# A recurrence with two feed-forward layers on one core: the first layer pipelined by chunks, its experts begun at step 74 instead of 207

## The chip, the cores and the metric

The kernel runs on one core of a Trainium2 chip. Five engines work side by side, each on its own queue in program order: TensorE (PE; its weight loads are PEld), VectorE (DVE), ScalarE (ACT), GpSimd (POOL) and SyncE (SP), which issues the DMAs. They meet only at semaphores: an instruction that waits holds up everything behind it on its engine. The metric is the time of one execution in device microseconds; the profile's span runs from the first to the last instruction.

## What is computed

Two layers, each x + s(xn) * silu(ffn(xn)) with xn the layer-normed x. B = 4 sequences, T = 512 tokens, D = 128, float32 throughout. Cut to what matters:

```
# layer 0: a recurrence over 512 steps, and a small attention plus a mixture of 8 experts
px = xn @ W_state.T + b_state ;  g = sigmoid(xn @ W_gate.T + b_gate)
for t in range(512):  state = tanh(px[:, t] + state) ;  s[:, t] = g[:, t] * state
hn = layernorm(xn) ;  q, k, v = split(hn @ in_proj.T + b)          # 16 heads of 8
attn: for each token t, causal softmax over the 4 sequences (index s), not over t
x1 = xn + attn @ out_proj.T + b ;  hn2 = layernorm(x1)
rp = softmax(hn2 @ router.T) ;  gates = top-2 of 8 experts
f = x1 + sum_e gates[e] * (gelu(hn2 @ w1[e]) @ w2[e])              # 128 -> 256 -> 128, all 8 computed
x = x + s * silu(f)
# layer 1: attention over the 16 heads of each token, and one chosen expert per sequence
qkv = xn @ w_qkv + b ;  k += positions ;  s = (softmax(q k^T / 8) v) @ w_out + b   # heads of 64
sel = argmax(policy(xn[:, -1])) ;  f = xn + 0.3 * (gelu(xn @ W1[sel] + b1) @ W2[sel] + b2) @ Wo ...
x = x + s * silu(f)
```

## The kernel before

Work is staged by chunks: CH = 4 chunks of 128 tokens, each of the four sequences. The backbone of layer 0 is the **chain**, one step per token: DVE adds `px[:, t] + state` for the four sequences (128 x 4 numbers, line L1329, result in PSUM bank 0), ACT takes the tanh (L906) into `state`, and so on, 512 times. Everything else of layer 0 is fitted between the steps. The order is written out by hand:

- On DVE a generator `side()` lists the other work in order. After each chain add it is run until a budget `FREE_US` = 0.3 us is spent; `until(t)` holds a piece back until step t. On ACT `side(t)` places pieces at fixed steps (`XNT_STEP`, `ATTT_STEP`, ...). A piece may begin with a wait on a semaphore, and the chain's next add or tanh stands behind that wait.
- `px` is made by PE (`proj_px`, L545), evacuated with its bias by ACT (L848) to SBUF, and read from there by the chain.
- **Front**: layer norm of each chunk (statistics on DVE L985/L989/L993, the power -0.5 on POOL in `deviation` L401, the normalisation on DVE L1019), transposes on PE (L528), the projections `heads` (PE L557, evacuated by DVE L1092), products of q and k on POOL (`qk_products`, L428), scores and softmax on DVE and ACT (L1102 to L1125, exp L878), products with v on POOL (`pv_products`, L439), their sums on DVE (`att_values`, L1133), output projection (`proj`, PE L551), x1 (`attention_sum`, DVE L1158), second norm, router (`router`, `logits`), and the choice of two experts (L1238 to L1277) for all four chunks at once.
- **Experts**: 32 pairs of chunk and expert, each `hidden(i)` (PE L626, two products of 512 columns into banks 1 to 4), gelu in four pieces of 256 columns (ACT L892), `mix_out(i)` (PE L636, eight products of 128 columns), and four accumulations on DVE (L1297). Expert i's gelu begins at step `MOE_STEP + MOE_PERIOD * i` = 207 + 9 i, its accumulation `MOE_LAG` = 20 steps later. A float32 product shows as two MATMUL rows in the trace, so `hidden` has 4 and `mix_out` 16.
- When a chunk's experts are summed, `prep(c)` gates and adds the chunk's states and takes the norm for layer 1.
- **Layer 1** works by UNITS = 8 units of 256 tokens with PE nearly always busy: projections (L678, L695), scores (L722), transposed probabilities (L732), values (L751), output (L762). Its PSUM tiles are spread over all eight banks (`RING`, `S`, `TR`, `O`, `PR`).

## Time and profile before

| | us |
|---|---|
| median of 3 runs | 535.36 (533.54 to 535.75) |
| profiled execution, device time | 536.42 |
| its span | 534.5 (so 1.92 lie outside the span) |
| busy: PE / PEld / DVE / ACT / POOL | 395.8 / 299.6 / 313.6 / 225.6 / 130.8 |
| first tanh of the chain begins | 12.8 |
| last tanh of the chain begins | 270.7 |

How to read it: the span has two parts of about equal length. Up to 270.7 the chain sets the time, 512 steps one after another, and its length is 512 times the mean step, 0.504 us. After it layer 1 sets the time, with PE busy for most of it. Shares over the whole span mix the two, so the stages are read apart.

### The profile page before, as it was taken

Reading aid. Unit: us, or ns where it says so; the run is one execution under the profiler, and the core shown is the slowest. Engines: PE = TensorE matmul, PEld = TensorE weight load, DVE = VectorE, ACT = ScalarE, POOL = GpSimd, SP = SyncE. Lnnn points to the kernel's source line nnn. Section 1 sums busy time; section 2 is a strip of 40 time slices with the busy share of each in tenths; the row PEclk is TensorE's granted clock in tenths of the full one; section 3 lists DMA queues with packets and bytes.
Section 4 is the critical chain, followed back from the end, with each engine's and each line's share of the span. In section 5 each row is a group of like instructions: output and inputs, shape, how many; then the busy total and the mean of one; then the engine's idle time right before and its main releaser. Section 6 shows DMA issues by size and latency. Waiting matters only on the chain.

```text
span 534.5 us, 13300 instructions
## 1 busy us (share of the span) xinstructions
PE 395.8 (74%) x5284; PEld 299.6 (56%) x5284; DVE 313.6 (59%) x1110; ACT 225.6 (42%) x910; POOL 130.8 (24%) x180
## 2 busy tenths in 40 slices
PE   3563024837699998999667088889899989899955
PEld 1231014733575665666455034777787968687855
DVE  2898888887466687877776107526345353436320
ACT  2533344433866666666531051424252615162412
POOL 3582653052000000010010002214161315131341
PEclk9786555555799999999969579899999999899979
DMA  7800000000000000000000720454553718062600
GB/s 234 344 1 0 1 0 1 1 0 0 2 1 1 1 1 1 2 2 1 2 0 13 164 62 1 101 61 108 65 130 52 150 29 153 14 147 58 127 13 11
DMA packets 44048, 27.45 MB, mean 51 GB/s; under 512 B 35410, under 2 KB 40530, under 8 KB 43474
## 3 DMA queue, kind: packets, MB, share of 16 engines
q1 hardware_dynamic: 43986, 26.60, 21.9%
q8 instruction: 41, 0.67, 0.5%
q14 instruction: 21, 0.17, 0.1%
HBM read 17.16 MB, written 9.44 MB: 50 GB/s over the span
## 4 chain that ended last, share of the span: by engine, by line
PE 42%; DVE 34%; ACT 13%; issue 6%; DMA 2%; SPq 2%; POOL 0%; DVEq 0%; ACTq 0%; POOLq 0%
DVE bank L1329 14%; PE bank L678 11%; PE bank L751 6%; ACT state L906 6%; DVE x L1297 6%; PE bank L762 6%; PE bank L695 5%; ACT heads_words L892 4%; PE bank L732 3%; PE bank L722 3%; PE bank L797 2%; DVE z_tok L1019 2%; DVE heads_words L1092 2%; PE bank L528 1%; PE bank L551 1%
## 5 line engine op out<-in xcount | busy, mean ns | idle before, releaser
L906 ACT ACTIVATE state<-bank 128x4 f32<-128x4 f32 x512 | 91.1, 178 | 121.2 <-DVE bank L1329 120.7
L1329 DVE TENSOR_TENSOR bank<-px,state 128x4 f32<-128x4 f32 x511 | 105.9, 207 | 53.0 <-ACT state L906 45.4
L636 PEld LDWEIGHTS bank<-w,heads_words 128*128 128x128 f32 x512 | 61.6, 196 | 36.6 <-ACT heads_words L892 35.1
L636 PE MATMUL bank<-w,heads_words 128*128 128x128 f32 x512 | 66.5, 284 | 13.5 <-ACT heads_words L892 12.2
L678 PEld LDWEIGHTS bank<-xn2T,w_qkv 128*64 128x64 f32 x1024 | 59.5, 143 | 9.2 <-DVE xn_tok L1390 8.9
L678 PE MATMUL bank<-xn2T,w_qkv 128*64 128x128 f32 x1024 | 61.4, 284 | 3.5 <-DVE xn_tok L1390 3.5
L626 PE MATMUL bank<-hnT,w 128*128 128x512 f32 x128 | 63.3, 620 | 0.3 <-issue 0.3
L919 ACT ACTIVATE heads_words<-bank,bqk 128x128 f32<-128x128 f32 x128 | 36.6, 368 | 42.5 <-PE bank L678 42.5
L493 POOL TENSOR_TENSOR sums_words<-sums_words,own_token 128x512 f32<-128x512 f32 x32 | 34.0, 1095 | 80.7 <-DVE sums_words L1381 80.7
L1365 DVE TENSOR_REDUCE sums_words<-bank 128x128 f32<-128x512 f32 x32 | 20.2, 683 | 57.1 <-PE bank L722 57.1
L401 POOL TENSOR_TENSOR rstd<-var,exps 128x4 f32<-128x4 f32 x12 | 12.2, 1019 | 154.3 <-DVE var L993 154.3
L892 ACT ACTIVATE heads_words<-bank 128x256 f32<-128x256 f32 x128 | 48.6, 380 | 0.4 <-PE bank L626 0.2
L1297 DVE SCALAR_TENSOR_TENSOR x<-bank,gates,x 128x128 f32<-128x128 f32 x128 | 44.3, 346 | 0.0
L762 PE MATMUL bank<-w_out,z_tok 64*64 64x128 f32 x1024 | 33.1, 276 | 4.9 <-issue 3.7
L1350 DVE TENSOR_TENSOR heads_words<-bank,early_words 128x512 f32<-128x512 f32 x32 | 22.1, 690 | 24.8 <-PE bank L678 24.8
L751 PE MATMUL bank<-sums_words,w 64*64 64x64 f32 x1024 | 34.5, 224 | 1.7 <-ACT sums_words L939 1.7
L751 PEld LDWEIGHTS bank<-sums_words,w 64*64 64x64 f32 x1024 | 31.1, 137 | 6.3 <-ACT sums_words L939 3.6
L502 POOL TENSOR_TENSOR hnT<-hnT,x 128x128 f32<-128x128 f32 x16 | 10.5, 654 | 95.4 <-DVE hnT L1396 95.4
L762 PEld LDWEIGHTS bank<-w_out,z_tok 64*64 64x64 f32 x1024 | 30.3, 137 | 6.2 <-issue 4.9
L626 PEld LDWEIGHTS bank<-hnT,w 128*128 128x128 f32 x128 | 23.3, 202 | 17.9 <-issue 13.9
L959 ACT ACTIVATE sums_words<-sums_words 128x512 f32<-128x512 f32 x8 | 5.0, 630 | 61.8 <-DVE sums_words L1373 61.8
L695 PE MATMUL bank<-w_qkv,xn2T 128*128 128x512 f32 x64 | 29.5, 603 | 0.8 <-issue 0.8
(136 smaller groups left out, 549.1 us busy)
## 6 DMA issues: line engine op xcount, KB each, us to landing
v_by_token<-xn_tok SPq DMA_DIRECT2D x16, 512.0 KB, 5.2
w<-v_by_token SPq DMA_DIRECT2D x64, 128.0 KB, 4.0
w<-in_w SPq DMA_DIRECT2D x2, 1024.0 KB, 8.5
w_qkv<-in_w_qkv SPq DMA_DIRECT2D x1, 1536.0 KB
ew<-in_experts SPq DMA_DIRECT2D x4, 257.5 KB, 3.1
x_tok<-in_x SPq DMA_DIRECT2D x4, 256.0 KB, 4.9
w_out<-in_w_out SPq DMA_DIRECT2D x1, 1024.0 KB
out_x<-hnT SPq DMA_DIRECT2D x8, 128.0 KB, 1.8
```

The costliest lines, as they stand in the source:

```text
L493: nc.gpsimd.tensor_tensor(pex[:, j, r].rearrange("p n (a g t) -> p (n a g) t", a=2, t=TB), sc1[:, j, r].rearrange("p n g -> p (n g)").unsq ...
L626: pe.matmul(bank[1 + n % 4][:], w1[:, (e * F + f * P):(e * F + (f + 1) * P)], h2T[:, c].rearrange("p b t -> p (b t)"), start=True, stop=Tr ...
L636: mm = pe.matmul(bank[5 + i % 2][:, b * D:(b + 1) * D], hg[:, (FT * i + f) % 4, b * P:(b + 1) * P], w2[:, e, f, :], start=(f == 0 and b == ...
L678: mm = pe.matmul(RING[use % 4][j * HD1:(j + 1) * HD1, n * P:(n + 1) * P], w_qkv[:, part, h * HD1:(h + 1) * HD1], xc(u, j), start=(n == 0), ...
L695: pe.matmul(RING[n][:], xc(u, j), w_qkv[:, 2, half * 512:(half + 1) * 512], start=True, stop=True).then_inc(v_ready, 1)
L751: mm = pe.matmul(O[r][top][j * HD1:(j + 1) * HD1, (2 * n + c) * COLS:(2 * n + c + 1) * COLS], vb[u % 2][rows, i, :], ptT[rows, j, n, c * C ...
L762: mm = pe.matmul(PR[j][top * 64:(top + 1) * 64, 0:D], onT[rows, h, top * 64:(top + 1) * 64], w_out[rows, h, :], start=(h == 0), stop=(h == ...
L892: o = nc.scalar.activation(hg[:, n % 4, cols], bank[1 + n % 4][:, cols], ACT.Gelu)
L906: nc.scalar.activation(state[:, t // P, :, t % P], bank[0][:, 0:B], ACT.Tanh).then_inc(chain_state, 1)
L919: q = nc.scalar.activation(qT[:, :, h * TB:(h + 1) * TB], RING[2 * quad % 4][:, n * P:(n + 1) * P].rearrange("p (i t) -> p i t", t=TB), AC ...
L1297: ins_ = nc.vector.scalar_tensor_tensor(out=x1[:, c, b, :], in0=bank[5 + i % 2][:, b * D:(b + 1) * D], scalar=gates[:, c * B + b, e:e + 1] ...
L1329: nc.vector.tensor_tensor(bank[0][:, 0:B], px[:, t // P, :, t % P], prev, ALU.add).then_inc(chain_sum, 1)
```

## The change

What it does, in six points. (1) The chain's input stays in PSUM: PE adds `b_state` by a product with a row of ones (one more 512-column product per chunk, and one more small DMA ahead of the first wait for weights), and DVE adds the state in place in bank 0 or 7; ACT's copies of px fall away. (2) The front is pipelined by chunks: chunk 0 runs through to its router before chunk 2's attention is done, and the choice of experts is made in three groups (chunk 0, chunk 1, chunks 2 and 3). (3) The normalisations of chunks 1 to 3 (first norm), of all chunks (second norm) and of chunks 0 to 2 (layer 1's norm) move from DVE to POOL. (4) The sums of weighted values (`att_values`) move from DVE to PE: ten products with the identity per chunk (`sum_att`). (5) Experts begin at step 74, with a period of 7 steps; `hidden` has two PSUM banks instead of four, and the rest of the front is issued on PE between the experts. The gate's bias is also a product on PE. (6) Banks 0 and 7 belong to the chain and all front tiles share banks 5 and 6; layer 1's tiles use banks 1 to 6, so that scores and values of a unit share banks.

```diff
-ATT_EXP_STEP = (53, 69, 88, 105)
-H2T_STEP = (134, 151, 174, 194)
-ROUTER_EXP_STEP = 204
-MOE_STEP = 207
-MOE_PERIOD = 9
-MOE_LAG = 20
-FREE_US = 0.3
+ATT_EXP_STEP = (27, 47, 124, 124)
+ATTT_STEP = (45, 77, 152, 164)
+H2T_STEP = (64, 102, 174, 190)
+ROUTER_EXP_STEP = (71, 134, 196)
+MOE_STEP = 74
+MOE_PERIOD = 7
+MOE_LAG = 16
+FREE_US = 0.42
+QK_STEP = 21
+ACT_FREE_US = 0.4
...
+            def norm(ln, c, src, dst):
+                gp.wait_ge(rstd_ready, ln * CH + c + 1)
+                for b in range(B):
+                    ins_ = nc.gpsimd.tensor_scalar(dst[:, c, b, :], src[:, c, b, :], mv[:, ln, c, b, 0:1],
+                                                   rstd[:, ln, c, b:b + 1], ALU.subtract, ALU.mult)
...
             def proj_px(c):
-                dst = fill_copy(("px", c))
-                pe.wait_ge(copied, COPY_AT[("xnT", c)] + 1)
-                pe.matmul(dst[:], w_state[:], xnT[:, c].rearrange("p b t -> p (b t)"),
-                          start=True, stop=True).then_inc(copy_ready, 1)
+                pe.wait_ge(*front_read(("xnT", c)))
+                if c >= 2:
+                    pe.wait_ge(chain_state, (c - 1) * P)
+                pe.matmul(PX[c % 2][:], b_state[:], ones[:].unsqueeze(1).broadcast_to([1, B, P]), start=True,
+                          stop=False, skip_group_check=True)
+                pe.matmul(PX[c % 2][:], w_state[:], xnT[:, c].rearrange("p b t -> p (b t)"),
+                          start=False, stop=True, skip_group_check=True).then_inc(px_ready, 1)
...
+            def sum_att(c):
+                pe.wait_ge(pv_prod, c + 1)
+                dst = fill(("att", c))
+                n = 0
+                for s in range(B):
+                    for u in range(s + 1):
+                        mm = pe.matmul(dst[:, s * P:(s + 1) * P], prod[:, c, n, :], ident[:], start=(n == 0),
+                                       stop=(u == s), skip_group_check=True)
+                        n += 1
...
             def hidden(i):
-                        pe.wait_ge(hg_ready, n - 3)
-                    pe.matmul(bank[1 + n % 4][:], w1[:, (e * F + f * P):(e * F + (f + 1) * P)],
+                    if n >= 2:
+                        pe.wait_ge(hg_ready, n - 1)
+                    pe.matmul(bank[1 + n % 2][:], w1[:, (e * F + f * P):(e * F + (f + 1) * P)],
...
             hidden(0)
+            sum_att(1)
+            proj(1)
             for i in range(CH * E):
                 if i + 1 < CH * E:
                     hidden(i + 1)
                 mix_out(i)
+                if i == 0:
+                    heads(3, (0, 1))
...
+                if i == 17:
+                    gate(0)
+                    gate(1)
...
             def scores(u):
                 for r in range(2):
+                    if r == 0 and u:
+                        pe.wait_ge(o_copied, 4 * u - 2)
...
             def experts():
                 for i in range(CH * E):
-                    yield from until(MOE_STEP + MOE_PERIOD * i + MOE_LAG)
+                    yield from until(moe_step(i) + MOE_LAG)
                     dve.wait_ge(y_ready, i + 1)
...
+            def gelus():
+                for n in range(CH * E * FT):
+                    yield from until(moe_step(n // FT) + MOE_PERIOD // 2 * (n % FT))
+                    act.wait_ge(hm_ready, n + 1)
...
-                nc.vector.tensor_tensor(bank[0][:, 0:B], px[:, t // P, :, t % P], prev, ALU.add).then_inc(chain_sum, 1)
+                now = PX[t // P % 2][:].rearrange("p (b t) -> p b t", b=B)[:, :, t % P]
+                nc.vector.tensor_tensor(now, now, prev, ALU.add).then_inc(chain_sum, 1)
```

`norm` above stands on POOL, `experts` on DVE and `gelus` on ACT; in every step's budget the last two come ahead of the front's pieces on their engine.

How the order moves, at three places. On PE before, from the end of the front (L528 is a transpose, L551 the router, L626 `hidden`, L636 `mix_out`):

```order
L528 MATMUL bank<-ident,z_tok 128x128 x4
L551 MATMUL bank<-w_router,hnT 128x8 x4
L626 MATMUL bank<-hnT,w 128x512 x4
L636 MATMUL bank<-w,heads_words 128x128 x8
L626 MATMUL bank<-hnT,w 128x512 x2
L636 MATMUL bank<-w,heads_words 128x128 x8
```

And PE in the changed kernel at the same place (L567 is the transpose, L589 router or `proj`, L652 `hidden`, L605 `sum_att`, L595 `heads`, L662 `mix_out`):

```order
L567 MATMUL bank<-ident,z_tok 128x128 x4
L589 MATMUL bank<-w_router,hnT 128x8 x4
L652 MATMUL bank<-hnT,w 128x512 x2
L605 MATMUL bank<-ident,heads_words 128x128 x10
L589 MATMUL bank<-w_op,heads_words 128x128 x4
L652 MATMUL bank<-hnT,w 128x512 x2
L662 MATMUL bank<-w,hg_words 128x128 x8
L595 MATMUL bank<-early_words,xnT 128x384 x2
L652 MATMUL bank<-hnT,w 128x512 x2
L662 MATMUL bank<-w,hg_words 128x128 x8
L595 MATMUL bank<-early_words,xnT 128x384 x2
```

Before, nothing but experts follows the last router; now the later chunks' front products stand between the experts, and the second `hidden` stands behind `sum_att` and `proj` of chunk 1.

On ACT before, in the middle of the experts (L892 gelu, L906 the chain's tanh, L867 the gate's tanh):

```order
L892 ACTIVATE heads_words<-bank 128x256
L906 ACTIVATE state<-bank 128x4
L867 ACTIVATE heads_words<-heads_words 128x256
L906 ACTIVATE state<-bank 128x4
L892 ACTIVATE heads_words<-bank 128x256
L906 ACTIVATE state<-bank 128x4 x2
L892 ACTIVATE heads_words<-bank 128x256
L906 ACTIVATE state<-bank 128x4 x3
```

On ACT in the changed kernel at steps 124 to 130 (L1014 gelu, L1029 tanh, L935 the exp of the attention):

```order
L1014 ACTIVATE hg_words<-bank 128x256
L1029 ACTIVATE state<-bank 128x4
L935 ACT_TABLE_LOAD
L935 ACTIVATE early_words<-early_words 128x256
L1029 ACTIVATE state<-bank 128x4
L1014 ACT_TABLE_LOAD
L1014 ACTIVATE hg_words<-bank 128x256
L1029 ACTIVATE state<-bank 128x4
L1014 ACTIVATE hg_words<-bank 128x256
L1029 ACTIVATE state<-bank 128x4
L935 ACT_TABLE_LOAD
L935 ACTIVATE early_words<-early_words 128x256
```

Before, all exponentials of layer 0 come ahead of the first gelu, with three table loads in the whole kernel; now exponentials of chunks 1 to 3 stand among gelus, with eleven.

On POOL in the changed kernel, from chunk 0's q and k products on (L450; L419 `deviation`, L425 `norm`, L468 bias, L432 to L435 `second_norm`, L460 `pv_products`):

```order
L450 TENSOR_TENSOR heads_words<-heads_words 128x512
L419 TENSOR_TENSOR rstd<-var,exps 128x4
L425 TENSOR_SCALAR xn_tok<-x_tok,mv,rstd 128x128 x4
L468 TENSOR_TENSOR sums_words<-xn_tok,early_words 128x512
L432 TENSOR_TENSOR again<-mv,rstd 128x4
L433 TENSOR_TENSOR again<-again,rstd 128x4
L434 TENSOR_SCALAR again<-again 128x4
L435 TENSOR_TENSOR again<-again,exps 128x4
L460 TENSOR_TENSOR heads_words<-early_words,heads_words 128x128 x10
```

Before, POOL's q and k products of chunks 0 to 2 stood one behind the other ahead of the first `pv_products`; now chunk 1's stand behind chunk 0's `pv_products`, and the norms stand in the same queue.

## Rows read from the trace of the kernel before

**Rows 1.** Busy time by stage (us; PE, PEld, DVE, ACT, POOL, granted clock, DMA).

```profile
13.00:139.00 126.00, 57.62 (x190) 39.28 (x191) 105.36 (x410) 50.85 (x257) 54.59 (x82) 0.61 0.10 38
139.00:264.00 125.00, 117.07 (x644) 80.49 (x643) 92.34 (x464) 82.43 (x416) 5.61 (x5) 0.99 0.00 1
```

**Rows 2.** The chain's tanh: ns min/median/max, first and last start.

```profile
L906 ACT ACTIVATE state<-bank x512: 171/178/213, 12.8 to 270.7; 128x4 f32<-128x4 f32 x171
```

**Rows 3.** Timeline of the bare chain: two adds with nothing between (start, us).

```profile
113.85 0.17 DVE L1329 TENSOR_TENSOR bank<-px,state 128x4 f32<-128x4 f32 x1 [0.24 <-ACT state L906]
...
114.27 0.17 DVE L1329 TENSOR_TENSOR bank<-px,state 128x4 f32<-128x4 f32 x1 [0.24 <-ACT state L906]
```

**Rows 4.** Timeline: DVE beside one long POOL instruction.

```profile
114.38 5.51 DVE L1019 TENSOR_SCALAR z_tok<-x,mv,rstd 128x128 f32<-128x128 f32 x1
114.43 5.39 POOL L469 TENSOR_SCALAR w_out<-w_out 128x2048 f32<-128x2048 f32 x1
```

**Rows 5.** DVE reading PSUM while POOL multiplies: ns min/median/max.

```profile
L1092 DVE SCALAR_TENSOR_TENSOR heads_words<-bank,again,early_words x16: 604/611/619, 26.5 to 57.0; 128x384 f32<-128x384 f32 x16
```

**Rows 6.** Timeline of PE in a burst of experts.

```profile
145.36 1.88 PE L626 MATMUL bank<-hnT,w 128*128 128x512 f32 x4
147.08 1.95 PE L636 MATMUL bank<-w,heads_words 128*128 128x128 f32 x16
...
155.87 1.88 PE L626 MATMUL bank<-hnT,w 128*128 128x512 f32 x4
...
167.41 1.88 PE L626 MATMUL bank<-hnT,w 128*128 128x512 f32 x4
...
171.33 1.88 PE L626 MATMUL bank<-hnT,w 128*128 128x512 f32 x4
```

**Rows 7.** Timeline of ACT at the switch from exp and tanh to gelu.

```profile
133.63 0.18 ACT L906 ACTIVATE state<-bank 128x4 f32<-128x4 f32 x1 [0.24 <-DVE bank L1329]
133.83 1.28 ACT L892 ACT_TABLE_LOAD   x1
135.12 0.38 ACT L892 ACTIVATE heads_words<-bank 128x256 f32<-128x256 f32 x1
```

**Rows 8.** Timeline of the start (PE's product for px and ln1's bias row).

```profile
9.47 2.08 PE L545 MATMUL bank<-xnT,w_state 128*128 128x512 f32 x2 [0.80 <-ACT xnT L847]
...
11.34 1.33 PE L589 MATMUL bank<-early_words,ln_b 128*128 128x384 f32 x2
```

**Rows 9.** POOL's groups by form: busy us, mean ns.

```profile
L439 POOL TENSOR_TENSOR heads_words<-early_words,heads_words 128x128 f32<-128x128 f32 x36 | 13.3, 407 | 0.0
...
L401 POOL TENSOR_TENSOR rstd<-var,exps 128x4 f32<-128x4 f32 x12 | 12.2, 1019 | 154.3 <-DVE var L993 154.3
...
L470 POOL TENSOR_SCALAR rows<-rows 128x128 f32<-128x128 f32 x1 | 0.6, 561 | 0.0
```

**Rows 10.** Timeline: POOL's q and k products of one chunk.

```profile
31.91 3.37 POOL L428 TENSOR_TENSOR heads_words<-heads_words 128x128 f32<-128x128 f32 x4 [1.04 <-DVE heads_words L1092]
```

**Rows 11.** DVE busy on one chunk's scores (busy us, count).

```profile
37.45:43.00 5.55, 2.98 (x7) 0.70 0.00 0
```

**Rows 12.** Timeline of DVE: first and last of eleven instructions from x1 to its variance.

```profile
110.17 0.42 DVE L1158 TENSOR_TENSOR x<-bank,sums_words 128x256 f32<-128x256 f32 x1
...
113.09 0.17 DVE L993 TENSOR_SCALAR var<-mv 128x4 f32<-128x4 f32 x1
```

**Rows 13.** Timeline of PE: the first `mix_out`.

```profile
138.05 3.78 PE L636 MATMUL bank<-w,heads_words 128*128 128x128 f32 x16 [5.53 <-ACT heads_words L892]
```

**Rows 14.** Timeline of PE behind the chain's end.

```profile
271.19 1.12 PE L528 MATMUL bank<-ident,xnT 128*128 128x128 f32 x4 [6.32 <-DVE xnT L1019]
...
274.27 9.31 PE L678 MATMUL bank<-xn2T,w_qkv 128*64 128x128 f32 x128
```

**Rows 15.** Timeline of layer 1: ACT's first two copies of a unit's values, PE's next scores.

```profile
401.19 1.08 ACT L931 COPY z_tok<-bank 128x512 f32<-128x512 f32 x2
...
402.12 0.10 PEld L713 LDWEIGHTS bank<-masks 64*64 64x64 bf16 x1
```

More of the change, by code:

```diff
@@ L553, in per_token @@
[L553 to L562 removed]
+                    mm = pe.matmul(dst[:, b * n:(b + 1) * n], lhs[:, b, :], rhs, start=(b == 0 and bias is None),
+                                   stop=(b == B - 1), skip_group_check=True)
@@ new lines, in per_token, with heads @@
+                mm.then_inc(front_ready, 1)
+            def heads(c, some=range(B)):
+                for b in some:
+                    pe.matmul(fill(("qkv", c, b))[:, 0:3 * D], xnT[:, c, b, :], w_in,
+                              start=True, stop=True).then_inc(front_ready, 1)
+            def sum_att(c):
[7 more added lines that the diff above has]
+                        n += 1
+                mm.then_inc(front_ready, 1)
@@ L593, in _ @@
-            heads(2)
-            heads(3)
-            turn_att(0)
-            proj(0)
-            turn_att(1)
-            proj(1)
+            turn_xn(0)
+            proj_px(0)
+            pe.wait_ge(ln1_b_ready, 1)
+            pe.matmul(fill(("bias", 0))[:, 0:3 * D], ln1_b[:], w_in, start=True,
+                      stop=True).then_inc(front_ready, 1)
+            pe.wait_ge(w_in_ready, 1)
+            heads(0)
+            turn_xn(1)
+            proj_px(1)
+            heads(1)
+            turn_xn(2)
@@ L897, in _, with until, read, copy @@
-            act.wait_ge(consts, 3)
+            def until(t):
+                while slot[0] < t:
+                    yield None
+            def read(use):
+                act.wait_ge(front_ready, FRONT_AT[use] + 1)
+                return front_bank(use)
+            def copy(use, dst, bias=None, scale=1.0):
+                c = use[1]
+                src = read(use)
+                for h in range(2):
+                    cols = slice(h * 256, (h + 1) * 256)
+                    o, i = columns(dst[:, c])[:, cols], src[:, cols]
+                    ins_ = (nc.scalar.copy(o, i) if bias is None else
+                            nc.scalar.activation(o, i, ACT.Identity, bias=bias, scale=scale))
+                    if h:
+                        ins_.then_inc(front_freed(use), 1)
+                    yield 0.37
@@ new lines, in prep_gate @@
+                dve.wait_ge(*front_read(("gate", c)))
+                m = [0, 0]
+                for h in range(2):
+                    i = slice(2 * h, 2 * h + 2)
+                    m[h] = own(nc.vector.scalar_tensor_tensor(out=flat(x1[:, c, i]), in0=flat(tz[:, c, i]), scalar=1.0,
+                                                              in1=flat(x1[:, c, i]), op0=ALU.add, op1=ALU.mult))
+                    yield 0.42
+                for h in range(2):
+                    i = slice(2 * h, 2 * h + 2)
+                    dve.wait_ge(vec, m[h])
+                    mixed[c] = own(nc.vector.scalar_tensor_tensor(out=flat(mix[:, c, i]), in0=flat(tg[:, c, i]), scalar=1.0,
+                                                                  in1=flat(x1[:, c, i]), op0=ALU.add, op1=ALU.mult))
+                    yield 0.42
@@ L1068, in prep, with prep_norm @@
                 yield from ln_stats(2, c, x_tok)
-                if meanwhile:
-                    meanwhile()
-                for _ in range(4):
-                    yield 0.3
+            def prep_norm(c):
                 yield from norm(2, c, x_tok, xn2_tok)
-            def pause(steps):
-                yield from until(slot[0] + steps)
+            mixed = [0] * CH
             def evac_xn2T(c):
-                dve.wait_ge(xn2T_ready, c + 1)
+                last = c == CH - 1
+                if last:
+                    dve.wait_ge(xn2T_ready, 1)
+                src = PX[1] if last else read(("x2T", c))
@@ L1306, in side @@
                         dve.sem_inc(z_ready, 1)
-                    yield 0.27
-                    if c and e == 2:
-                        spare = prep(c - 1)
-                    for _ in range(4):
-                        yield next(spare, 0.0) or 0.1
-                    if c and e == 7:
-                        yield from spare
-                    if c >= 2 and e == 1:
-                        yield from evac_xn2T(c - 2)
-            work = side()
+                    yield 0.35
+            streams = [experts(), front()]
             budget = 0.0
@@ L1337, in _ @@
             slot[0] = 10 ** 6
-            for _ in work:
+            while next_of(streams) is not None:
+                pass
+            for _ in prep_gate(CH - 1):
                 pass
```

784 lines of the change are left out of this document (413 added, 371 removed).

## The prediction, made before the changed kernel was run

> **What bounds the kernel now.** I read the busy time by stage first, since shares over the whole span mix two parts [rows 1]. Between 13 and 139 us DVE is busy for 105.36 of 126 us and PE for less than half, at a granted clock of 0.61. Between 139 and 264 us PE is busy for 117.07 of 125 us at 0.99. Next the chain's tanh: 512 of them, the first at 12.8, the last at 270.7, so a step takes 0.504 us in the mean [rows 2]. The timeline shows what a bare step costs: two adds with nothing between them start at 113.85 and 114.27, so 0.42, and I use 0.417 within the reading of those stamps [rows 3]. 512 bare steps are 213.5 us; the chain loses some 44 us to what stands between its instructions.
>
> Two causes of the loss can be read. One is work on DVE that waits for POOL: a DVE normalisation of only 128 columns takes 5.51 us, and ends within 0.1 us of the long POOL instruction beside it [rows 4]. The chain's own add, with two SBUF operands, is of that kind. DVE instructions that read PSUM are not held: sixteen of them take 604 to 619 ns while POOL multiplies [rows 5]. The other is plain work of DVE and ACT in the same queue.
>
> The burst of experts shows how near PE is. From 155.87 to 167.41 and to 171.33, one expert in the chain's pace takes 3.92 us, nine steps of 0.436. In the burst behind the first `hidden` (145.36 to 155.87) three experts take 10.51, or 3.50 each, PE never idle: `hidden` 1.72, `mix_out` 1.78 [rows 6]. So the chain sets the pace with a period of nine steps, and PE would set it with eight (3.49 us of chain) or fewer. This is the number on which the forecast rests.
>
> **Part 1: the start.** The product with `b_state` is one more 512-column product ahead of the first add. The same product takes 2.08 us there [rows 8]. Ahead of it lies one more small DMA to issue, for which I put 0.4 (estimate, 0 to 1); ACT's copies of px fall away, about 1 us (three gelu-sized pieces of 0.38 [rows 7]). First tanh 12.8 + 2.1 + 0.4 − 1.0 = 14.3.
>
> **Part 2: the front, up to hidden(1).** The gain is that the chain's add, now in PSUM, is no longer held by POOL: a step of front work comes nearer to 0.42. The loss is that chunk 0 goes through a serial path in 78 steps, and each piece of it stands on DVE or ACT ahead of a chain instruction, so what is late stops the chain. At bare speed step 78 is at 14.3 + 78 × 0.417 = 46.8, at the speed of before at 14.3 + 78 × 0.504 = 53.6. The path, from rows:
>
> - POOL: `deviation` 1.02, four norms at 0.56 = 2.2 [rows 9], about 1.9 for `second_norm` (four small instructions; an estimate, between one and four times half of the 1.02), 3.37 for the products of q and k [rows 10]. With the heads of chunk 0 evacuated at about 18 (estimate: the first add and four evacuations of 0.61 [rows 5], mixed with steps), the products are there at about 27; DVE asks for them at step 21, 23 us.
> - Scores: 2.98 busy on DVE [rows 11], the exp, the heads of chunk 1 and the probabilities: about 38. Ten products with v at 0.407 [rows 9] and the next chunk's 3.37 behind them: 45.6, asked for at step 39.
> - POOL's deviation and norms of the next chunk, 3.3: 49. A transpose 1.12 [rows 14]; `sum_att`, twenty rows of 0.111 at full clock (1.78 / 16) or 0.236 at the low one (3.78 / 16 [rows 6, 13]), 2.2 to 4.7. I take the low one, since PE is mostly idle in this stretch and the clock of the front was 0.61: 54. Copy and `proj`, 2; x1 to its variance 3.1 [rows 12]: 60.
> - POOL's `deviation` and norms 3.3: 63. Heads of chunk 2 on PE, transposes, copies, router: 68. Choice of experts, some twenty small instructions of 0.2 us (0.17 for the variance's [rows 12]), among steps: 73 to 76. The first `hidden`, then `sum_att` and `proj` of chunk 1, which stand ahead of the second: 77 to 79.
>
> I take 79 for hidden(1) and step 78. Bounds: 66 if a third of these waits overlap; 88 if each costs one queue delay more.
>
> **Part 3: the experts.** 31 periods of 3.50 and a last `mix_out` 1.78 = 110.3. PE now has more to do among them: sums of chunks 2 and 3, projections, routers, six transposes, gate biases, 136 rows of 128 columns at 0.111 = 15.1; heads of chunk 3, eight rows of 384 columns at 0.32 (three quarters of 0.43) = 2.6; 16 rows of 512 columns (px and gates) at 0.43 (1.72 / 4) = 6.9. Together 24.6. The floor is 134.9 us, 4.21 an expert. Against it stand 7 steps of 0.436 = 3.05 us. So PE sets the time here, and DVE's wait for `y_ready` and ACT's for `hm_ready`, in order ahead of the next add and tanh, stop the chain: 229 steps, which cost 100 us by the pace of [rows 6], take 135 or more. This is where time is lost that before was chain time: in it the chain gets a step per 0.59 us or worse.
>
> On top: waits of PE for front pieces that are late (`sum_att` for POOL, routers for the second norm), 5.5 (0 to 8). The clock's rise at the beginning, 2: the first `mix_out` of before took 3.78 against 1.78 [rows 6, 13]. And table loads. Before there are three, and the one into gelu takes 1.28, begins 20 ns behind the tanh and is followed by the gelu at once [rows 7]. In the changed order eleven stand on ACT, so eight more, 10.3 us of ACT in the chain; as PE is the bound, part of it lies beside PE's lead. I take half, 5 (0 to 10.3). Sum 134.9 + 5.5 + 2 + 5 = 147.4 (135 to 155).
>
> The Trainium skill ("ScalarE: Activation LUTs", section "What ACT_TABLE_LOAD costs") gives a switch 1283 ns of load and about 1380 ns of drain, 2.66 us together. By that page eight more would be an estimate of 21.3 us on ACT instead of 10.3. This trace shows the load with the same length, and no drain between tanh, load and gelu [rows 7].
>
> **Part 4: the rest of the chain.** The last accumulation stands at about step 307. Behind it are 205 steps with little beside them: 205 × 0.417 = 85.5 (84 to 88), with PE idle, though layer 1 is PE's work. Chain's end 79 + 147.4 + 85.5 = 312 (285 to 331) against 270.9: +41.
>
> **Part 5: layer 1.** Its first projections begin 3.4 us behind the chain's end before (274.27 against 270.9 [rows 14]); a transpose of 1.12 ahead of them should now be the most of it: −2.3. In the units, scores wait for the copies of the unit before, as they share banks: before, scores begin at 402.12, when two copies of 1.08 from 401.19 are still running [rows 15]; that wait is 0.15 a unit, seven units +1. Together −1.3.
>
> **Sum.** 536.4 + 41 − 1.3 = 576. The profiled execution, 536.4, is 1 us above the median, well within the 0.5% (2.7 us) that a measurement of this kernel can tell from no change.
>
> **Rivals.**
>
> *A, the front is less late.* If the waits of part 2 overlap (POOL's norms ready ahead of DVE's demand, PE at the high clock), hidden(1) comes at 60: 60 + 147.4 + 85.5 = 293, so 557. For it: POOL is busy for 54.59 of 126 us only [rows 1], and the chain without stalls would be at step 78 at 47. Against it: the pieces of one chunk are serial, whatever the sum of busy time. Chance 0.18.
>
> *B, table loads and waits are all paid.* If each switch stops ACT, and PE, which then waits for gelu with only two banks for `hidden`, loses its lead, or if each costs double: 10 to 16 us more, 588 to 592. By the skill's drain (the page above) it would be the upper of the two. For it: `hidden` has two banks instead of four, so PE's lead over ACT is one expert. Against it: the gelu right behind the load. Chance 0.13.
>
> *C, not slower: both floors are met.* Front at nearly bare speed (hidden(1) at 50) and experts at 134.9 give 50 + 134.9 + 85.5 = 270.4: no change, 535. The deciding point is hidden(1) plus the experts' length = 186.7 us; I stand at 226. Chance 0.06.
>
> *D, faster: an expert fits into its seven steps.* If PE needs no more than 3.05 us an expert, inserts included, the chain never waits and ends at 14.3 + 512 × 0.436 = 237.5, so 502. For it: without POOL's stalls the chain could do it. Against it: 3.50 back to back in [rows 6], before any insert. Chance 0.03.
>
> **How the numbers follow.** The likeliest case, as summed, has 0.60 and a range of its own from 562 to 590. A and B take in 548 to 598, which leaves out C, D and the tails. Faster by over 0.5%: D and a part of C, 0.05. Within 0.5%: the rest of C, 0.04. Slower: 0.91.
>
> **What the profile after would show.** Between about 79 and 226 us `hidden` and `mix_out` stand back to back, an expert every 4.2 to 4.8 us, the clock near 1, and DVE's idle time ahead of its accumulations is ended by PE. Behind it come some 200 steps of 0.417 with PE idle, the last tanh near 312. The chain's adds stay near 0.17 with no row of several us beside POOL. ACT has eleven table loads. DVE waits for POOL's q and k products of chunk 1 at about step 39. I am wrong if the last expert comes before 190 us (then A or C), if adds in PSUM are longer than those of before, or if layer 1 takes more than 2 us longer through its shared banks.

## The result, and the profile of the changed kernel

The changed kernel takes 580.01 us in the median of four runs (579.47 to 582.67), the kernel before 535.24 on the same chip: 1.0852 times as long, 95% interval 1.0811 to 1.0894. The forecast was 576 us, range 548 to 598. The profiled execution took 579.47 us with a span of 577.7, against 534.5 before.

Busy time by stage, in the columns of [rows 1]: the front, the experts, and the chain behind them.

```profile
14.00:80.00 66.00, 36.63 (x116) 22.62 (x115) 37.50 (x172) 20.66 (x102) 41.14 (x66) 0.71 0.17 66
80.00:226.00 146.00, 140.08 (x793) 99.68 (x792) 92.48 (x460) 87.69 (x379) 39.25 (x49) 0.99 0.00 1
...
231.00:316.00 85.00, 3.65 (x14) 2.49 (x15) 39.19 (x224) 36.00 (x203) 9.76 (x11) 0.50 0.00 0
```

The middle row points to who sets the pace: PE is busy for 140.08 of 146 us, while DVE is at 63% and ACT at 60%. In the last row PE does 3.65 us of work in 85, at a granted clock of 0.50 (1.2 GHz), and layer 1 waits behind it. Three groups mark where these stages begin and end, each with the ns of one (min/median/max) and its first and last start: the chain's tanh, its add, and the accumulation of the experts' results.

```profile
L1029 ACT ACTIVATE state<-bank x512: 158/177/195, 14.0 to 315.4; 128x4 f32<-128x4 f32 x171
...
L1445 DVE TENSOR_TENSOR bank<-bank,state x511: 152/171/171, 15.1 to 315.2; 128x4 f32<-128x4 f32 x171
...
L1422 DVE SCALAR_TENSOR_TENSOR x<-bank,gates,x x128: 340/342/353, 87.0 to 230.1; 128x128 f32<-128x128 f32 x128
```

Against [rows 2] the last tanh comes 44.7 us later. No add is longer than 0.171 us, where those of before reached 3.48: the gain that the change holds is there, but it is small beside what it pays.

The front, DVE's timeline at the places where it stands still (start, length, in brackets the idle time before it and who ended it):

```profile
27.31 0.61 DVE L1241 TENSOR_REDUCE early_words<-heads_words 128x16 f32<-128x128 f32 x2 [2.44 <-POOL heads_words L450]
...
42.74 0.61 DVE L1241 TENSOR_REDUCE early_words<-heads_words 128x16 f32<-128x128 f32 x2 [4.65 <-POOL heads_words L450]
...
48.60 0.17 DVE L1445 TENSOR_TENSOR bank<-bank,state 128x4 f32<-128x4 f32 x1 [1.64 <-ACT state L1029]
...
54.29 0.42 DVE L1272 TENSOR_TENSOR x<-bank,sums_words 128x256 f32<-128x256 f32 x1 [5.10 <-PE bank L589]
...
78.91 0.42 DVE L1272 TENSOR_TENSOR x<-bank,sums_words 128x256 f32<-128x256 f32 x1 [2.30 <-PE bank L589]
```

Each time the chain's next add is queued behind the waiting instruction (at 48.60 it waits itself, for a tanh that is late on ACT), so these are chain time. POOL's queue shows why the pieces are late:

```profile
18.98 3.13 POOL L425 TENSOR_SCALAR xn_tok<-x_tok,mv,rstd 128x128 f32<-128x128 f32 x4
...
35.77 3.68 POOL L460 TENSOR_TENSOR heads_words<-early_words,heads_words 128x128 f32<-128x128 f32 x10 [1.19 <-DVE early_words L1263]
39.41 3.30 POOL L450 TENSOR_TENSOR heads_words<-heads_words 128x128 f32<-128x128 f32 x4
...
58.45 3.30 POOL L425 TENSOR_SCALAR z_tok<-x,mv,rstd 128x128 f32<-128x128 f32 x4
```

A normalisation of one chunk takes POOL 3.13 to 3.30 us, 0.79 in the median for each of its four instructions. On PE the transposes of chunk 2 stand ahead of chunk 0's `sum_att`, so the longest wait, the 5.10 us for x1, goes back to POOL too: PE idles until POOL's norm of chunk 2 is done, and then needs 4.35 us for the sums, at a granted clock of 0.59 between 42 and 54 us.

```profile
46.96 1.12 PE L567 MATMUL bank<-ident,xn_tok 128*128 128x128 f32 x4 [13.07 <-POOL xn_tok L425]
47.87 4.35 PE L605 MATMUL bank<-ident,heads_words 128*128 128x128 f32 x20
```

PE's timeline from the second `hidden`, and two experts with little between them:

```profile
76.72 2.08 PE L589 MATMUL bank<-w_op,heads_words 128*128 128x128 f32 x8 [2.95 <-ACT heads_words L927]
78.59 3.62 PE L652 MATMUL bank<-hnT,w 128*128 128x512 f32 x4
...
90.20 1.88 PE L652 MATMUL bank<-hnT,w 128*128 128x512 f32 x4
91.92 1.95 PE L662 MATMUL bank<-w,hg_words 128*128 128x128 f32 x16
93.70 1.88 PE L652 MATMUL bank<-hnT,w 128*128 128x512 f32 x4
...
223.81 2.68 PE L662 MATMUL bank<-w,hg_words 128*128 128x128 f32 x22
```

From 90.20 to 93.70 an expert takes the 3.50 us of [rows 6] again. From 78.59 to the end of the last `mix_out` (223.81 + 2.68 = 226.5) are 147.9 us, or 4.6 an expert. ACT's table loads stand in pairs around each exp:

```profile
108.35 1.28 ACT L935 ACT_TABLE_LOAD   x1
109.64 0.42 ACT L935 ACTIVATE early_words<-early_words 128x256 f32<-128x256 f32 x1
109.97 0.16 ACT L1029 ACTIVATE state<-bank 128x4 f32<-128x4 f32 x1
110.14 1.28 ACT L1014 ACT_TABLE_LOAD   x1
111.44 0.38 ACT L1014 ACTIVATE hg_words<-bank 128x256 f32<-128x256 f32 x1
```

### The profile page after: what moved, and what is told of

It reads as the page before. It is cut to its first block, busy times and chain, and to the rows that moved or that the text cites. A ratio compares the mean times of both kernels' runs of the same rounds, so it can differ in the third digit from the quotient of the medians.

```text
span 577.7 us, 13500 instructions
## 1 busy us (share of the span) xinstructions
PE 402.6 (70%) x5364; PEld 304.7 (53%) x5364; DVE 282.3 (49%) x1084; ACT 234.1 (41%) x912; POOL 161.8 (28%) x221
## 4 chain that ended last, share of the span: by engine, by line
PE 61%; DVE 12%; ACT 10%; POOL 7%; issue 5%; DMA 2%; SPq 2%; POOLq 0%; ACTq 0%; DVEq 0%
PE bank L747 11%; PE bank L662 8%; PE bank L652 8%; DVE bank L1445 6%; ACT state L1029 6%; PE bank L824 6%; PE bank L835 6%; PE bank L764 4%; PE bank L805 3%; PE bank L589 2%; PE bank L793 2%; POOL xn_tok L425 2%; PE bank L867 2%; PE bank L567 2%; PE bank L605 1%
## 5 line engine op out<-in xcount | busy, mean ns | idle before, releaser
L1029 ACT ACTIVATE state<-bank 128x4 f32<-128x4 f32 x512 | 90.6, 177 | 123.2 <-DVE bank L1445 122.0
L1445 DVE TENSOR_TENSOR bank<-bank,state 128x4 f32<-128x4 f32 x511 | 86.2, 169 | 101.0 <-ACT state L1029 94.5
L662 PEld LDWEIGHTS bank<-w,hg_words 128*128 128x128 f32 x512 | 62.6, 193 | 15.4 <-issue 15.3
L652 PE MATMUL bank<-hnT,w 128*128 128x512 f32 x128 | 66.1, 632 | 4.7 <-ACT hg_words L1014 4.6
L662 PE MATMUL bank<-w,hg_words 128*128 128x128 f32 x512 | 62.5, 276 | 0.0
L419 POOL TENSOR_TENSOR rstd<-var,exps 128x4 f32<-128x4 f32 x12 | 12.3, 1023 | 159.5 <-DVE var L1124 159.5
L1014 ACT ACTIVATE hg_words<-bank 128x256 f32<-128x256 f32 x128 | 47.8, 383 | 13.1 <-PE bank L652 12.6
L567 PE MATMUL bank<-ident,state 128*128 128x128 f32 x16 | 3.4, 352 | 68.0 <-ACT state L1029 68.0
L567 PEld LDWEIGHTS bank<-ident,state 128*128 128x128 f32 x16 | 2.4, 179 | 68.7 <-issue 41.0
L652 PEld LDWEIGHTS bank<-hnT,w 128*128 128x128 f32 x128 | 22.5, 199 | 25.4 <-ACT hg_words L1014 12.7
```

Of the source, the lines that this page charges most:

```text
L652: pe.matmul(bank[1 + n % 2][:], w1[:, (e * F + f * P):(e * F + (f + 1) * P)], h2T[:, c].rearrange("p b t -> p (b t)"), start=True, stop=Tr ...
L662: mm = pe.matmul(bank[3 + i % 2][:, b * D:(b + 1) * D], hg[:, (FT * i + f) % 4, b * P:(b + 1) * P], w2[:, e, f, :], start=(f == 0 and b == ...
L1014: o = nc.scalar.activation(hg[:, n % 4, cols], bank[1 + n % 2][:, cols], ACT.Gelu)
L1029: nc.scalar.activation(state[:, t // P, :, t % P], PX[t // P % 2][:].rearrange("p (b t) -> p b t", b=B)[:, :, t % P], ACT.Tanh).then_inc(c ...
L1445: nc.vector.tensor_tensor(now, now, prev, ALU.add).then_inc(chain_sum, 1)
```

## The experiments

Theory 1 is the prediction's: a serial front makes the experts start late, PE sets their pace, and what remains of the chain then runs bare. The rivals are named in each expectation. The first four runs shared a chip, as did the next four and the three behind them; each is given as its ratio to the kernel before on its own chip.

**Period 9 instead of 7.** The edit, without the later pieces of the front that move with it:

```diff
-MOE_PERIOD = 7
-MOE_LAG = 16
+MOE_PERIOD = 9
+MOE_LAG = 20
```

> The changed kernel with a period of 9 steps instead of 7 (accumulation 20 steps behind the gelu instead of 16; later pieces of the front and the two late products for the chain's input moved to fit). Theory 1, PE sets the pace of the experts: they last as long as before (about 150 us from 79 us on), but 373 chain steps lie up to their end instead of 307; the 66 steps saved at the end are worth 66 x 0.417 = 27 us. 553 us (550 to 565, the upper end if moved front pieces make new waits). Rival 2, the stage is long through waits for front pieces and table loads that each step pays for: the stage grows with its steps and the end stays, 576 to 584. In the profile theory 1 wants PE busy for over 90% of the stage still.

Measured: 560.97 us, ratio 1.0469 (1.0382 to 1.0557). Inside the range of theory 1, toward its upper end, and far from rival 2. The stage did not become longer in proportion to its steps: last accumulation 242.2 us, last tanh 299.6. PE is busy for 147.49 of the 161 us from 80 to 241.

```profile
80.00:241.00 161.00, 147.49 (x799) 104.30 (x798) 105.03 (x544) 100.32 (x450) 43.53 (x54) 0.96 0.00 1
```

So 12 us of the expected 27 went into a longer stage, and the rest came. From the first accumulation to the last the stage is 13.1 us longer than in the changed kernel. In it PE is busy for 7.9 us more (141.5 against 133.6), at a mean granted clock of 0.95 against 1.00, and idle for 5.2 more, of which 3.1 are waits for gelus (7.7 against 4.6).

**No gelu.**

```diff
-    o = nc.scalar.activation(hg[:, n % 4, cols], bank[1 + n % 2][:, cols], ACT.Gelu)
+    o = nc.scalar.activation(hg[:, n % 4, cols], bank[1 + n % 2][:, cols], ACT.Tanh)
```

> The changed kernel with tanh in place of gelu in the experts of the first layer (so its output is not the reference's): tanh and exp need no switch, and nine table loads of 1.28 us go. Theory 1 (loads are half beside PE's lead): 5 us, 575 us (570 to 579). Rival 3 (each switch is paid, and more than its row shows): 12 to 24 us, 556 to 568. Rival 0 (all hidden): 579 to 581.

Measured: 573.46 us, ratio 1.0665 (1.0588 to 1.0741). The trace has 3 loads instead of 11: nine are gone from the first layer, and one of gelu has come in layer 1. The last tanh begins at 308.9 instead of 315.4, 6.5 us earlier, and rival 3 falls. (By the ratios it would be 10 us, but the kernel before goes from 533.50 to 540.30 on that chip; I go by the trace.) Not all of the 6.5 are loads. Between the first and the last accumulation, where eight of the nine stood, 3.8 us are gone (139.3 instead of 143.1), and PE's waits for gelus fall from 4.6 to 1.8: at most 0.5 of each 1.28 is paid. The other 2.7 come ahead of the first accumulation. There the first load is gone, but `hidden(1)` begins only 0.7 us earlier (77.87) and takes 1.88 us instead of 3.62, and the products of `proj` ahead of it 1.16 instead of 2.08: PE's clock was at its higher level there.

**Half of `mix_out`.**

```diff
-                for f in range(FT):
+                for f in range(1):
...
```

> The changed kernel with half of mix_out left out (the second four of its eight products, so half of each expert's output is missing): 0.89 us of PE less for each expert, 28.5 us in all. Theory 1: the stage shortens by most of that, down to where the next wait takes over: 552 to 567. Rival 2 (waits for front pieces set the stage): under 5 us, 575 to 580.

Measured: 564.0 us, ratio 1.0513 (1.0433 to 1.0593); last accumulation 216.3, last tanh 301.6. Of 28.5 us of PE taken away the chain got 13.8 back, 11.6 of them between the first accumulation and the last (131.5 us instead of 143.1). Rival 2 falls. But PE's work came back by less than half: the experts still come every 4.2 us ((216.3 - 84.8) / 31), where PE alone would need 0.89 less than 4.6, and PE is busy for 120.26 of 135 us.

```profile
80.00:215.00 135.00, 120.26 (x539) 73.39 (x537) 94.29 (x475) 88.62 (x385) 39.33 (x50) 0.95 0.00 1
```

Two things took the rest. From the first accumulation to the last PE is busy for 18.1 us less than in the changed kernel (115.5 instead of 133.6) and not for some 28, as its mean clock was 0.95 instead of 1.00. And its idle time is 6.5 us longer (16.0 instead of 9.5), of which 2.0 are waits for gelus (6.6 instead of 4.6).

**The chain's input in SBUF again.**

```diff
+                    nc.scalar.copy(columns(px[:, c])[:, cols], PX[c % 2][:, cols]).then_inc(px_copied, 1)
...
-                nc.vector.tensor_tensor(now, now, prev, ALU.add).then_inc(chain_sum, 1)
+                nc.vector.tensor_tensor(now, px[:, t // P, :, t % P], prev, ALU.add).then_inc(chain_sum, 1)
```

> The changed kernel with point 1 undone in one respect: ACT copies the chain's input of each chunk from PSUM to SBUF (8 more copies of 256 columns), and the chain's add reads it there, so with two SBUF operands, as before. Theory 1: the adds wait for POOL again. In the kernel before they cost 53.0 us for 217 adds between 13 and 139 us, 0.244 each against 0.17, so 16 us; here POOL is busy for 41 us in the front, much of it while DVE waits for POOL's result anyway, and behind it PE sets the pace: 3 to 12 us more plus 1 for the first copy, 584 to 593, and rows of the add above 1 us. Rival 4 (the place of the operand is worth nothing here): 579 to 582.

Measured: 592.58 us, ratio 1.1017 (1.0936 to 1.1098). Theory 1 at its upper end; rival 4 falls. Adds of up to 3.38 us are back (the price holds ACT's eight copies too, and the first add comes 1.3 us later):

```profile
L1462 DVE TENSOR_TENSOR bank<-ew,state x511: 152/174/3384, 15.9 to 329.6; 128x4 f32<-128x4 f32 x171
```

The last tanh comes 14.4 us later. Of them 4.3 are there at the first accumulation, 7.3 more at the last, and 2.8 behind it: the loss is not one of the front alone.

**The input in PSUM as the only change.** In the kernel before, for chunks 0 and 1 (`chain_at(t)` is the column of step t in bank 0 or 7; the tanh reads it there):

```diff
-                o, i = columns(dst[:, c])[:, cols], copy_bank(use)[:, cols]
+                o, i = (bank[7 * c] if dst is px and c < 2 else columns(dst[:, c]))[:, cols], copy_bank(use)[:, cols]
...
-                nc.vector.tensor_tensor(bank[0][:, 0:B], px[:, t // P, :, t % P], prev, ALU.add).then_inc(chain_sum, 1)
+                nc.vector.tensor_tensor(chain_at(t), chain_at(t) if t < 2 * P else px[:, t // P, :, t % P], prev, ALU.add).then_inc(chain_sum, 1)
```

> The kernel before with one part of the change alone: for chunks 0 and 1, ACT's existing copy of the chain's input (with its bias) goes to PSUM banks 0 and 7 instead of SBUF, and the chain's add works in place there; chunks 2 and 3 as before, nothing else. Theory 1 (an add that reads PSUM is not held by POOL): the adds of 13 to 139 us lose the excess of 53.0 - 217 x 0.17 = 16 us; some of it comes back as waits of the front's own DVE work. 8 to 16 us less than the kernel before, ratio 0.970 to 0.985, and no add over 0.3 us in that stretch. Rival 4 (DVE waits for POOL in any case, in the instruction behind): within 0.5%.

Measured: 524.82 us, ratio 0.9798 (0.9755 to 0.9841): faster than both kernels, in the range of theory 1. One statement of it missed: an add of 1.88 us is left, because it is queued behind a normalisation that is held itself.

```profile
104.11 5.51 DVE L1024 TENSOR_SCALAR z_tok<-x,mv,rstd 128x128 f32<-128x128 f32 x1
107.81 1.88 DVE L1334 TENSOR_TENSOR bank<-bank,state 128x4 f32<-128x4 f32 x1
...
115.87 3.48 DVE L1246 TENSOR_TENSOR ex<-lg,r 128x128 f32<-128x128 f32 x1
```

**Later and longer.**

```diff
-QK_STEP = 21
-MOE_STEP = 74
-MOE_PERIOD = 7
-MOE_LAG = 16
+QK_STEP = 33
+MOE_STEP = 118
+MOE_PERIOD = 11
+MOE_LAG = 25
```

> The changed kernel with experts from step 118 instead of 74, a period of 11 instead of 7, and the front's waits spread to fit (q and k scores of chunk 0 asked for at step 33, later pieces after them). Theory 1: both terms that lost time go: DVE and ACT ask for chunk 0's pieces when they are there, and PE needs 4.2 to 4.8 us an expert for 11 steps of 0.436 = 4.8. The end of the chain then comes near that of the kernel before, whose mean step was 0.504: 270 to 280 against 315.4, so 535 to 546. Rival 2 (waits for POOL's pieces and table loads are paid wherever they stand): above 555.

Measured: 540.63 us, ratio 1.0117 (1.0055 to 1.0178), last tanh 271.4. Theory 1 holds: some 40 us come back by the order alone, with all the work of the change still in it, and the kernel before is not beaten.

**q and k first.** In POOL's queue:

```diff
-            pv_products(0)
             qk_products(1)
+            pv_products(0)
```

> The changed kernel with two pieces of POOL's queue exchanged: the q and k products of chunk 1 ahead of the products with v of chunk 0. The profile shows DVE, and the chain behind it, idle for 4.65 us ahead of the scores of chunk 1. Theory 1 (the front is one serial path; a wait taken away comes back at the next piece, here the sums of chunk 0 behind the later products with v): 0 to 2 us less, 578 to 580. Rival 5 (the wait is worth its own length): 4 to 5 us less, 575 to 576.

Measured: 574.45 us, ratio 1.0729 (1.067 to 1.0788), near the value of rival 5. In the trace the wait of 4.65 is gone and stands one piece later, where the changed kernel had 1.64, and x1 comes no earlier than at 54.29:

```profile
48.55 0.17 DVE L1445 TENSOR_TENSOR bank<-bank,state 128x4 f32<-128x4 f32 x1 [5.24 <-ACT state L1029]
54.37 0.42 DVE L1272 TENSOR_TENSOR x<-bank,sums_words 128x256 f32<-128x256 f32 x1 [5.23 <-PE bank L589]
```

The last tanh begins at 312.3 instead of 315.4. PE's rows show where these 3 us come from, first the exchange, then the changed kernel's router (its `proj` and `hidden(1)` stand above, at 76.72 and 78.59):

```profile
46.92 1.11 PE L567 MATMUL bank<-ident,xn_tok 128*128 128x128 f32 x4 [12.09 <-POOL xn_tok L425]
...
64.88 1.06 PE L589 MATMUL bank<-w_router,hnT 128*128 128x8 f32 x8 [1.88 <-ACT hnT L928]
...
75.14 1.16 PE L589 MATMUL bank<-w_op,heads_words 128*128 128x128 f32 x8 [3.31 <-ACT heads_words L927]
76.14 1.88 PE L652 MATMUL bank<-hnT,w 128*128 128x512 f32 x4
```

```profile
65.13 1.87 PE L589 MATMUL bank<-w_router,hnT 128*128 128x8 f32 x8 [1.94 <-ACT hnT L928]
```

In either order the transposes of chunk 2, and with them all that follows, wait for POOL's norm of chunk 2, until 46.92 and 46.96. POOL's queue had begun 0.8 us later in this execution (18.67 instead of 17.87) and had caught up by then, since a wait of 1.19 us ahead of its products with v is gone: some 0.8 us is what the exchange is worth in this trace. The lead behind it, 4.1 us at the first `mix_out` (77.86 instead of 82.00), is the same program on a faster PE: 1.06, 1.16 and 1.88 us where the changed kernel's rows take 1.87, 2.08 and 3.62. So the trace is with theory 1, and the time with rival 5; I repeated the run beside the changed kernel (below).

**Four of ten sums.**

```diff
-                    for u in range(s + 1):
+                    for u in range(1):
...
```

> The changed kernel with 4 of the 10 products of each sum of weighted values (so six of ten terms are missing): 12 rows of PE less for each chunk. At 0.111 us in the experts (chunks 2 and 3) and 0.22 at the lower clock in the front (chunks 0 and 1) that is 2.7 + 5.3 us of PE. Theory 1: the two in the front lie on the serial path, those in the stage are PE's bound: 3 to 8 us less, 572 to 577. Rival 6 (the sums lie beside other waits): under 2 us.

Measured: 576.4 us, ratio 1.0774 (1.0714 to 1.0834); last tanh 312.5, 2.9 us earlier. At the lower edge of theory 1, but not for its reason. The sums of chunk 0 are 2.4 us shorter (1.91 instead of 4.35), yet they begin 2.7 us later (the transposes ahead of them at 49.68 instead of 46.96), x1 comes at 54.57 instead of 54.29, and `hidden(1)` at 78.42 instead of 78.59. Of the 2.9 us 1.5 are there at the first accumulation (85.5), as `hidden(1)` took 2.59 us instead of 3.62, and 1.3 come among the experts, where 2.7 was put. The sums on PE (point 4) look like a small term; what they cost is not settled by this run.

**The changed kernel and the exchange, side by side.** No edit in the first; the second is the exchange above.

> The changed kernel itself once more, on the chip of the next two, so that they are compared with it there: 1.08 to 1.09 times the kernel before, as measured first. If its PE clock rises at another time between 62 and 80 us than in the first profile (0.50 between 62 and 70 there), that part of the front is scatter and not the order of the queue.

> The exchange of the two pieces of POOL's queue again, beside the changed kernel on the same chip. Its first run was 5 us faster than the changed kernel's on another chip, with the wait returned in full (5.24 us at the next piece) and x1 at the same time (54.37 against 54.29 us); in its profile PE's clock stood at 0.84 between 62 and 66 us against 0.50, and hidden(1) began 2.4 us earlier. Theory 1 (a wait moved, the clock scattered): within 2.5 us of the changed kernel. Rival 5 (the exchange is worth its wait): 4 to 6 us less than it.

Measured: 581.54 us for the changed kernel (571.86 to 582.43) and 578.35 for the exchange, ratio 1.0818 (1.0783 to 1.0853). The first has no ratio on record. The exchange's profiled execution took 2246.34 us, and its trace is not used; the other six go from 576.24 to 580.80. The difference of the medians is 3.2 us, between the two theories, but the changed kernel alone scatters by 10.6 us, and its fastest execution is faster than all of the exchange: a gain is not shown. The granted clock goes with the time: its mean is 0.865 in the execution of 571.86 us and 0.856 to 0.861 in the other five. The changed kernel's second profile has its last tanh at 315.1. PE's clock is at the lower level between 62 and 66 us in both its profiles, at 0.84 with the exchange, and at 0.89 in the run with half of `mix_out`, whose front is unchanged:

```profile
62.00:66.00 4.00, 2.06 (x9) 1.54 (x9) 1.72 (x8) 1.93 (x10) 3.83 (x8) 0.50 0.00 0
```

```profile
62.00:66.00 4.00, 1.75 (x10) 1.12 (x8) 1.78 (x9) 1.92 (x9) 3.75 (x8) 0.89 0.00 0
```

(The changed kernel first, then half of `mix_out`.) What lets the clock rise at one time or another in the same front was not tried; by the trace of the first exchange all but some 0.8 us of its lead is the clock's.

**Late, with period 8.** As "later and longer", with `MOE_PERIOD = 8` and `MOE_LAG = 18`, and the later pieces of the front moved to fit.

> The changed kernel with experts from step 118 and a period of 8, the front's waits spread as in the run with a period of 11. The last accumulation stands at step 384, near the 373 of the run that began at 74 with a period of 9 (561 us). Theory 1: PE still sets the pace of the experts (4.2 to 4.7 us against 8 x 0.436 = 3.5), so the difference between the two is the front: some 30 more steps are done when the experts begin at 80 to 88 us, and the chain ends 6 to 14 us earlier than at 299.6: 547 to 556. Rival 2 (the front's waits are the same wherever they stand): 559 to 563.

Measured: 559.64 us, ratio 1.0499 (1.0448 to 1.055). My number missed, and the rival's value was met, if not its reason. Last accumulation 241.7, last tanh 295.4, so the chain does end 4.2 us earlier than with period 9 from step 74 (299.6), not 6 to 14. The mistake was to credit the steps done at the experts' beginning. They begin later here (first accumulation at 94.6 instead of 86.0) and end at the same time (241.7, 242.2). What counts is the time and the step at which they end: 384 against 373, 11 steps of 0.417 = 4.6 us.

**Short POOL instructions.** In the kernel with only the input in PSUM (the sum of the first positions is cut up in the same way):

```diff
-            nc.gpsimd.tensor_scalar(w_out[:], w_out[:], 0.5, None, ALU.mult).then_inc(halved, 1)
+            for h in range(H1):
+                ins_ = nc.gpsimd.tensor_scalar(w_out[:, h], w_out[:, h], 0.5, None, ALU.mult)
+            ins_.then_inc(halved, 1)
```

> The kernel with the chain's input of chunks 0 and 1 in PSUM, and POOL's two long instructions of the front cut up: the halving of w_out (2048 columns, 5.39 us) into 16 pieces of 128 columns, the first positions (3.61 us) too. In its profile before, a DVE normalisation beside the first took 5.51 us with an add behind it, and a subtraction beside the second 3.48 us. Theory 1 (a DVE instruction with SBUF operands waits for the end of the POOL instruction that runs): each wait shrinks to a piece of about 0.6 us, 4 to 7 us less than 524.8, ratio to the kernel before 0.966 to 0.974. Rival 7 (DVE waits until POOL has no piece left): the rows stay at 4 to 9 us, 0.978 to 0.985.

Measured: 515.07 us, ratio 0.9607 (0.9572 to 0.9642), the fastest kernel of this study and more than theory 1 asked for. POOL needs 8.18 us for the pieces instead of 5.39, and no DVE instruction beside them takes longer than 0.45; the rows of 5.51, 1.88 and 3.48 have no counterpart. Last tanh 251.5 instead of 259.7: 8.2 us come from the chain, and the medians differ by 9.8.

```profile
104.04 8.18 POOL L475 TENSOR_SCALAR w_out<-w_out 128x128 f32<-128x128 f32 x16
...
L915 ACT ACTIVATE state<-bank x512: 171/178/209, 12.8 to 251.5; 128x4 f32<-128x4 f32 x171
```

**One account for all of them.** The end of the chain is the start of the last accumulation plus the steps behind it at 0.417 us:

| kernel | first accumulation | last accumulation | its step | steps left x 0.417 | sum | last tanh |
|---|---|---|---|---|---|---|
| before | 143.5 | 269.5 | 506 | 2.5 | 272.0 | 270.7 |
| changed | 87.0 | 230.1 | 307 | 85.5 | 315.6 | 315.4 |
| period 9 | 86.0 | 242.2 | 373 | 58.0 | 300.2 | 299.6 |
| no gelu | 84.3 | 223.6 | 307 | 85.5 | 309.1 | 308.9 |
| half of `mix_out` | 84.8 | 216.3 | 307 | 85.5 | 301.8 | 301.6 |
| input in SBUF | 91.3 | 241.7 | 307 | 85.5 | 327.2 | 329.8 |
| later and longer | 91.2 | 260.8 | 484 | 11.7 | 272.5 | 271.4 |
| late, period 8 | 94.6 | 241.7 | 384 | 53.4 | 295.1 | 295.4 |

The changed kernel finishes its experts 39 us sooner than before and then has 199 more steps to go, with nothing for PE to do. The table accounts for what lies behind the experts; why they end when they do is read from the runs above.

## Why the forecast came out, point by point

- **Start.** 14.3 forecast, 14.0 measured.
- **Front.** hidden(1) was put at 79 and began at 78.59. On the way some pieces came earlier than put: the products for chunk 1 at 42.7 instead of 45.6, x1's sum at 54.3. One price was wrong: a normalisation on POOL at 0.56 us an instruction, from a row of the same shape with a constant operand [rows 9]; with two operands read per partition it takes 0.79 in the median, 1 us more a chunk. The meeting at 78.59 is partly luck: up to x1's variance (57.1 instead of 60) the pieces ran nearly 3 us ahead of the path as put, and behind it that lead was lost, with PE's clock at 0.50 from 62 to 70 us and a wait of 2.95 us of `proj` for ACT's copies. The wait of 4.65 moved on in full in the exchange, as a serial path has it.
- **Experts.** 147.4 forecast, 147.9 measured from hidden(1) to the last `mix_out`, and the direction of each cause is shown by an experiment: PE's work (half of `mix_out`, period), loads (no gelu). The size is partly luck. PE is busy for 142.0 of the 147.9 us and idle for 5.9; I had put 136.9 of work (the floor and the clock) and 10.5 of waits and loads. "PE is the bound" holds only in part: half of `mix_out` gave 11.6 us of 28.5. And the place of the wait was wrong. I had DVE idle ahead of its accumulations until PE was done; all 128 of them together had 0.1 us of it. The chain stops mostly on ACT: between 80 and 226 us ACT is idle for 12.6 us ahead of gelus, until `hidden` is done, and for 18.5 ahead of front tiles that PE makes (DVE for 6.3).
- **Table loads.** 5 of 10.3 us put for the stage, 3.8 measured between the first and the last accumulation; the 6.5 at the chain's end hold PE's clock too. The Trainium skill's page "ScalarE: Activation LUTs", section "What ACT_TABLE_LOAD costs", would make an estimate of 9 x 2.66 = 23.9 us for these nine on ACT. The load's own 1.28 agrees in the trace above; its drain shows in no row here, as the exp begins 0.01 us behind the load, and the chain of the run without gelu is 6.5 shorter in all. In the case for rival B a sum slipped: 10 to 16 us more than 576 are 586 to 592, not 588.
- **Rest of the chain.** This term was short: I let it begin with the last `mix_out` (226.5), but the last accumulations begin 3.6 us later, in the chain's order. The chain's end came at 315.6 instead of 312, which is nearly all of the 3.5 us between the forecast of 576 and the profiled 579.47.
- **Layer 1.** 262.3 us behind the last tanh's start against 263.8 before, 1.5 less, where I put 1.3. It is not a confirmation: among the other runs with the same layer 1 this length goes from 259.1 (period 9) to 265.4 (input in SBUF), and what makes this scatter was not tried.
- **PSUM.** I counted the gain of the PSUM input only as a front nearer to bare speed. Undone in the changed kernel, with ACT's copies back, it is worth 12.6 us of the medians (592.58 against 580.01, on different chips) or 8.8 by the ratios, and alone in the kernel before 2.0%. What the norms on POOL (point 3) cost or give was not tried alone.

## What to carry to other kernels

When two engines work through one stage, ask first what the faster order does to the one that is already near its bound: here nine bare steps of chain (3.92 us) covered a bare expert on PE (3.50), and seven (3.05) did not. A serial chain that runs beside a stage should end with it; what it has left is paid bare, so the figure to compare is the time and the step at which the other work ends. Of a change with many points try the promising one alone: the input in PSUM by itself gave 2.0%, where the whole change lost 8.5%.

## What the runs showed of the hardware

- A DVE normalisation and a subtraction, both on SBUF, were held until the POOL instruction beside them ended, and an add on PSUM queued behind the first waited too (5.51 and 1.88 us beside 5.39 of POOL). Not every DVE instruction on SBUF is: in the changed kernel a statistics instruction took 0.28 us beside POOL's norms (at 20.59) and 0.29 with POOL idle (at 15.77). Cutting POOL's work into 16 pieces made POOL slower (8.18 us) and took DVE's wait away, so the hold ends with the piece. The Trainium skill, page "SBUF — State Buffer", section "SBUF: two separate sides", describes an exclusive lock on a shared port pair, held for a whole instruction by whichever engine starts first. These rows agree on how long it is held; by the recorded starts of [rows 4] DVE was 0.05 us ahead, and yet it waited.
- A POOL instruction of 128 columns took 0.53 us with a constant (the pieces of `w_out`) and 0.79 with two operands read per partition, both in the median.
- PE's granted clock between 62 and 66 us was 0.50 (the changed kernel twice, no gelu) or 0.85 to 0.89 (period 9, half of `mix_out`) in different executions of the same front. It moves single products by a factor of two (`hidden(0)`, four rows, took 3.76 us at the lower level; four such rows later take 1.88), and `hidden(1)` took between 1.88 and 3.62 us in these kernels. Differences of 2 or 3 us between two profiles of this front are no evidence of a cause by themselves.
